# A tanh recurrence on one core: the passes on the high halves of the targets first, those on the low halves last

**Profile.** The page is one execution under the profiler, slowest core; times in us unless marked ns, Lnnn a source line. Parts: engine busy times, 40 slices in busy tenths (PEclk is TensorE's granted clock), DMA queues, the critical chain, the costliest instruction groups (busy, mean ns, idle before and its releaser), DMA issues.

```text
span 878.7 us, 11070 instructions
## 1 busy us (share of the span) xinstructions
PE 863.3 (98%) x4055; PEld 409.2 (47%) x4055; DVE 677.3 (77%) x745; ACT 724.6 (82%) x1000; POOL 6.8 (1%) x20
## 2 busy tenths in 40 slices
PE   6999999999999999999999999999999999999997
PEld 4544444444445444444445444444444544444444
DVE  6597778778797777777887778778778787777885
ACT  4479989898787988989787898989878798898983
POOL 3000000000000000000000000000000000000000
PEclk9799999999999999999999999999999999999998
DMA  3000000000000000000000000000000000000000
GB/s 129 1 1 1 1 1 1 1 25 1 1 1 12 1 1 1 1 1 24 1 1 1 13 1 0 1 1 1 1 1 0 5 9 1 1 1 1 1 1 13
DMA packets 6365, 5.63 MB, mean 6 GB/s; under 512 B 412, under 2 KB 6312, under 8 KB 6312
## 3 DMA queue, kind: packets, MB, share of 16 engines
q1 hardware_dynamic: 6144, 4.92, 1.8%
q10 hardware_dynamic: 168, 0.01, 0.0%
HBM read 3.88 MB, written 1.05 MB: 6 GB/s over the span
## 4 chain that ended last, share of the span: by engine, by line
PE 95%; DVE 3%; ACT 1%; DMA 1%; issue 0%; SPq 0%
PE ps L183 92%; PE ps L365 1%; ACT tgt L456 1%; DVE t_lo L592 1%; DMA x_rows<-in_r_x_dram 1%; PE ps L276 1%; PE ps L285 1%; DVE t_hi L590 0%; PE ps L316 0%; DVE row_max L495 0%; DVE tgt L586 0%; DVE t_lo L516 0%; DVE g L620 0%; ACT u_sb L409 0%; DVE row_up L501 0%
## 5 line engine op out<-in xcount | busy, mean ns | idle before, releaser
L456 ACT ACTIVATE tgt<-ps,bias,back 128x512 f32<-128x512 f32 x624 | 468.8, 774 | 109.7 <-PE ps L183 108.6
L592 DVE SCALAR_TENSOR_TENSOR t_lo<-tgt,t_hi 128x1024 f16<-128x1024 f32 x312 | 382.2, 1225 | 164.2 <-ACT t_hi L467 156.7
L183 PE MATMUL ps<-t_lo,w_hi 128*128 128x512 f16 x1264 | 480.2, 380 | 0.8 <-DVE t_lo L592 0.7
L183 PE MATMUL ps<-t_hi,w_hi 128*128 128x512 f16 x1264 | 480.2, 380 | 0.0
L183 PE MATMUL ps<-t_hi,w_lo 128*128 128x512 f16 x1264 | 480.0, 380 | 0.0
L183 PEld LDWEIGHTS ps<-t_lo,w_hi 128*128 128x128 f16 x1264 | 124.0, 98 | 151.0 <-DVE t_lo L592 1.7
L183 PEld LDWEIGHTS ps<-t_hi,w_lo 128*128 128x128 f16 x1264 | 123.7, 98 | 150.0 <-issue 1.1
L183 PEld LDWEIGHTS ps<-t_hi,w_hi 128*128 128x128 f16 x1264 | 123.7, 98 | 147.7 <-issue 0.8
L590 DVE TENSOR_SCALAR t_hi<-tgt 128x1024 f16<-128x1024 f32 x217 | 149.0, 687 | 5.7 <-ACT tgt L456 5.3
L456 ACT ACTIVATE tgt<-u_sb,bias 128x512 f32<-128x512 f32 x206 | 136.2, 710 | 0.1
L609 DVE SCALAR_TENSOR_TENSOR g<-tgt,g 128x1024 f32<-128x1024 f32 x99 | 120.6, 1218 | 1.3 <-ACT tgt L456 1.3
(11 more groups left out here) (68 smaller groups left out, 134.6 us busy)
## 6 DMA issues: line engine op xcount, KB each, us to landing
x_rows<-in_r_x_dram SPq DMA_DIRECT2D x4, 512.0 KB, 3.4
w_rows<-in_L_rec_Ws_dram SPq DMA_DIRECT2D x5, 256.0 KB, 5.6
out_dram<-y_sb SPq DMA_DIRECT2D x4, 256.0 KB, 2.2
w_in_rows<-in_L_rec_W_in_dram SPq DMA_DIRECT2D x1, 256.0 KB, 4.3
head_rows<-in_L_rec_W_head_dram SPq DMA_DIRECT2D x1, 128.0 KB, 5.6
b_head_all<-in_L_rec_b_head_dram SPq DMA_DIRECT2D x1, 64.0 KB, 5.2
w_scale<-in_L_rec_scales_dram ACTq DMA_DIRECT2D x1, 2.5 KB, 3.3
bias_rows<-in_L_rec_b_in_dram ACTq DMA_DIRECT2D x1, 1.0 KB
```

Source lines behind the costliest of these rows:

```text
L183: last = nc.tensor.matmul(out, w[:, k, cols], v[:, k, :], start=(start and k == 0 and i == 0), stop=(k == HB - 1 and i == len(ops) - 1), s ...
L456: nc.scalar.activation(tgt[l][:, parity, o, :], source, ACT.Tanh, bias=bias[:, 1 + l, o:o + 1], scale=scale).then_inc(tanh_done[l], 1)
L592: nc.vector.scalar_tensor_tensor(out=t_lo[l][:, parity], in0=t, scalar=T_UP[w], in1=t_hi[l][:, parity], op0=ALU.mult, op1=ALU.subtract).th ...
```

**Old kernel.**

| what | value |
|---|---|
| time, median of 3 runs | 881.0 us (880.99 to 881.02) |
| time of the profiled execution | 880.46 us |
| its span | 878.7 us |
| TensorE (PE) busy | 863.3 us, 98% of the span |
| VectorE (DVE) busy | 677.3 us, 77% |
| ScalarE (ACT) busy | 724.6 us, 82% |
| chain that ended last, by engine | PE 95%, DVE 3%, ACT 1% |
| granted TensorE clock, 0 to 30 us, 30 to 60 us, 60 to 860 us | 0.89, 0.94, 1.00 |
| the passes from 29.41 to 33.68 us | 0.43 us from start to start |

**Reference program.**

```python
x_emb = x @ W_in.T + b_in
Wsc = Ws * scales[:, None, None]
h0 = jnp.zeros((L, x.shape[0], H), x.dtype)
def step(h, _):
    pre = jnp.concatenate([x_emb[None], h[:-1]], axis=0)
    tgt = jnp.tanh(jnp.einsum('lbi,loi->lbo', pre, Wsc) + bs[:, None, :])
    return 0.5 * h + 0.5 * tgt, None
h_final, _ = jax.lax.scan(step, h0, None, length=30)
y = h_final[-1] @ W_head.T + b_head
```

**Change tried.** Each product now makes its passes on `t_hi` first (four for one output half) and its passes on `t_lo` last (two). Ahead of the first it waits for the high half alone, and ahead of the first pass on `t_lo` for the low half. The products that feed the first layer (`product_t0`, `product_u`) are reordered in the same way; `product_t0` keeps its wait. Count, operands and width of the passes stay. Each of the 312 products and each of the four `product_u` gets more waits on semaphores.

```diff
--- before.py
+++ after.py
@@ -176,18 +176,17 @@
         def flat(ap):
             return ap.rearrange("p a b -> p (a b)")
 
-        def passes_of_half(out, weights_hi, weights_lo, moving_hi, moving_lo, o, k, start):
+        def passes_hi(out, weights_hi, weights_lo, moving_hi, o, k, start):
             cols = slice(o * P, (o + 1) * P)
-            ops = [(weights_hi, moving_lo), (weights_hi, moving_hi), (weights_lo, moving_hi)]
-            for i, (w, v) in enumerate(ops):
-                last = nc.tensor.matmul(out, w[:, k, cols], v[:, k, :], start=(start and k == 0 and i == 0),
-                                        stop=(k == HB - 1 and i == len(ops) - 1), skip_group_check=True)
-            return last
-
-        def passes(out, weights_hi, weights_lo, moving_hi, moving_lo, o, start):
-            for k in range(HB):
-                last = passes_of_half(out, weights_hi, weights_lo, moving_hi, moving_lo, o, k, start)
-            return last
+            nc.tensor.matmul(out, weights_hi[:, k, cols], moving_hi[:, k, :], start=(start and k == 0), stop=False,
+                             skip_group_check=True)
+            nc.tensor.matmul(out, weights_lo[:, k, cols], moving_hi[:, k, :], start=False, stop=False,
+                             skip_group_check=True)
+
+        def pass_lo(out, weights_hi, moving_lo, o, k):
+            cols = slice(o * P, (o + 1) * P)
+            return nc.tensor.matmul(out, weights_hi[:, k, cols], moving_lo[:, k, :], start=False, stop=(k == HB - 1),
+                                    skip_group_check=True)
 
         def folds_until(n):
 
@@ -292,15 +291,21 @@
                     for k in range(HB):
                         if o == 0 and c == 0:
                             pe.wait_ge(w_lo_done[0], k + 1)
-                        last = passes_of_half(ps[:, SETUP_BANK + o, :], a_hi, a_lo, xT_hi, xT_lo, o, k, True)
+                        passes_hi(ps[:, SETUP_BANK + o, :], a_hi, a_lo, xT_hi, o, k, True)
+                    for k in range(HB):
+                        last = pass_lo(ps[:, SETUP_BANK + o, :], a_hi, xT_lo, o, k)
                     last.then_inc(t0_mm, 1)
 
             def product_u(c):
                 for o in range(HB):
+                    for k in range(HB):
+                        if o == 0:
+                            pe.wait_ge(t0_hi_done, HB * c + k + 1)
+                        passes_hi(ps[:, SETUP_BANK + o, :], w_hi[:, 1], w_lo[:, 1], t0_hi, o, k, True)
                     for k in range(HB):
                         if o == 0:
                             pe.wait_ge(t0_done, HB * c + k + 1)
-                        last = passes_of_half(ps[:, SETUP_BANK + o, :], w_hi[:, 1], w_lo[:, 1], t0_hi, t0_lo, o, k, True)
+                        last = pass_lo(ps[:, SETUP_BANK + o, :], w_hi[:, 1], t0_lo, o, k)
                 last.then_inc(u_mm, 1)
 
             pe.wait_ge(ident_ready, 1)
@@ -345,14 +350,19 @@
 
             def layer(l, n):
                 w, parity = n % WAVES, n % 2
-                pe.wait_ge(split_done[l - 1], n + 1)
+                pe.wait_ge(hi_part[l - 1], n + 1)
                 if w in FOLD:
                     pe.wait_ge(folded[l], folds_until(n))
                 for o in range(HB):
                     if n > 0 and w not in FOLD:
                         pe.wait_ge(tanh_done[l], HB * (n - 1) + o + 1)
-                    passes(ps[:, Z_BANK[l] + o, :], w_hi[:, l], w_lo[:, l], t_hi[l - 1][:, parity],
-                           t_lo[l - 1][:, parity], o, w == 0).then_inc(mm_done[l], 1)
+                    for k in range(HB):
+                        passes_hi(ps[:, Z_BANK[l] + o, :], w_hi[:, l], w_lo[:, l], t_hi[l - 1][:, parity], o, k, w == 0)
+                    if o == 0:
+                        pe.wait_ge(split_done[l - 1], n + 1)
+                    for k in range(HB):
+                        last = pass_lo(ps[:, Z_BANK[l] + o, :], w_hi[:, l], t_lo[l - 1][:, parity], o, k)
+                    last.then_inc(mm_done[l], 1)
 
             def head(c):
                 for k in range(HB):
```

**After the run.** New time over old: 0.9983, so close to no change.

| | before | after |
|---|---|---|
| time, median of 22 runs | 880.85 us | 878.93 us |
| ratio, 95% interval | | 0.9983 (0.9975 to 0.9991) |
| time of the profiled execution | 880.46 us | 879.70 us |
| its span | 878.7 us | 877.9 us |
| TensorE busy | 863.3 us | 862.2 us |

By the ratio the change makes the kernel 0.17% faster, 1.5 us; its interval, 0.0009 to 0.0025 of 881 us, is 0.8 to 2.2 us. The medians differ by more, 1.92 us or 0.22%, and the means by less, 1.42 us: five of the 22 runs before took 878.0 us, 2.9 us under the median, and one of the 22 after took 876.1 us, 2.8 us under its own. The two profiled executions are only 0.76 us apart.

The account below looks back on a forecast made before the run. TensorE was taken to bound the kernel almost from end to end; pauses of 0.25, 0.56 and 0.43 us sum to 1.24 us off 881.0 us, likeliest 879.75 us, a gain within 0.2%, widened by the clock at the start; unlikely slowdown to 932 us.

Parts of the forecast that it names:

- The steady part gives nothing: Steady part: nothing to win, since a product that may start earlier still finds TensorE busy with the one ahead.
- The three pauses: TensorE's waits for a low half: 0.25 us in first product_u, 0.56 at end of fill, 0.43 ahead of last product.
- The sum of 1.24 us: The three pauses added up, 0.14% of 881.0 us, giving 879.75 us as the likeliest time.
- the 0.2% that was given as the limit without help from the clock: Whole kernel: a gain over 0.2% would need the clock's shift at the start as well as the three pauses.
- The strongest way to the other side: Each new wait inside a product drains TensorE's pipeline: 0.380 us a pass, 312 times 0.164 us, 51 us; given little chance.
- The clock at the start: Passes around 30 us run at half clock, 0.43 us apart; if its rise moves, some gain or lose 0.22 us each.

**Why the prediction was right, and what its sum leaves open.**

**The steady part gives nothing: right.** It was said that a product which may start earlier finds TensorE busy with the one ahead of it. From the transposes of the second chunk's rows to those of the fourth's it is 421.75 us before and 421.74 us after the change. With the new order in the steady part alone it is 421.74 us too, and the kernel took 880.75 us against 880.86 us.

**The three pauses: right, and they are the main cause.** TensorE waited for a low half in three places on the path that sets the end: 0.25 us in the first product_u, 0.56 us at the end of the pipeline's fill, 0.43 us ahead of the last product. All three are gone after the change, and at these three places the changed kernel's trace gains 0.25, 0.56 and 0.43 us on the other. What covers each wait are the four passes on the high half, 0.86 us: the first pass on the low half follows them after 0.216 us. With the new order in the fill alone the kernel took 879.61 us, 1.25 us less, and its interval (0.9979 to 0.9997) leaves out a ratio of 1; with it in the last product alone it took 880.11 us, 0.75 us less, which its interval (0.9981 to 1.0002) doesn't tell from nothing.

**The sum of 1.24 us, for a likeliest time of 879.75 us: inside the interval, but read from one trace.** By the ratio the gain is 1.5 us, with 0.8 to 2.2 us as its interval, and 1.24 us lies in it. The medians differ by 1.92 us, 0.22%, which is a little over the 0.2% that was given as the limit without help from the clock. The term that was fixed too firmly is the pause at the end of the fill: 0.56 and 0.55 us in two traces of the kernel before, but 0.14, 0.19, 0.23 and 0.36 us in four other traces with the old order there, whose start lagged by about 1 us and whose half clock lasted beyond 35 us. In an execution like those the three pauses sum to 0.8 to 1.0 us. The other two are firm in all six traces that have them, 0.23 to 0.25 us and 0.42 to 0.44 us. So the pauses can't account for more than 1.24 us; what the medians show beyond that, 0.7 us or more, isn't shown to belong to the change.

**What those 0.7 us are not, and what they can be.** They are not the steady part (421.74 against 421.75 us in the traces). Nor are they a better clock in the last head that came with the last pause's going: with the new order in the fill alone the pause was there and the second half of the head ran at the full clock all the same, 1.57 us against 2.43 us in the kernel before. With six added passes in the idle time ahead of the head, both orders had it at 1.57 us in their traces, and the medians were still 2.05 us apart. In that pair the two traces, 1.90 us apart, show the rest: the pauses make 1.1 us, the clock near 30 us makes 1.66 us, and a later start of the new order takes 0.85 us back. There the half clock (1.2 GHz) lasted 10.2 us in the old order and 6.8 us in the new. Whether the new order favours the short stretch is open: 6.8 us in two of the four traces with the new order in the fill, 10.2 us in the other two and in all six with the old order. In the trace of the changed kernel itself it lasted 10.2 us, so there the clock at the start gave nothing. With eight passes left out in the steady part of both orders the medians were 1.29 us apart, but one of the two lies between two groups of runs, so this pair decides nothing.

**The strongest way to the other side, that a wait inside a product drains the pipeline (932 us): it did not come about.** The added waits cost nothing that the trace shows, since passes on either side of one stay 0.216 us apart. The Trainium skill, in "TensorE: Matmul & The Clock Gate", "Architectural detail: the array is 16× 32×32, not 1× 128×128", says that TensorE's queue can pull weight loads ahead of matmuls that are still running; the trace agrees: in the changed kernel the weight load for a pass on the low half starts at 400.54 us, together with the last pass on the high half, which runs for 0.38 us, and the pass on the low half starts 0.21 us later.

**The clock at the start, named as what widens the range: right.** The way from the first column products to the first pass behind the second ones took 11.7 to 11.9 us in eight traces and 10.26 us in the two with the short half clock, 1.4 to 1.7 us less and so more than the three pauses together. In the kernel before the passes behind the column products ran at the half clock (1.2 GHz) until 33.7 us, in the changed kernel until 35.0 us, and with eight passes left out of it until 32.2 us. The Trainium skill, in the same page, "What's actually happening", says that the clock's control runs free and doesn't start anew with a kernel, so that the moment of a change varies from run to run. The ten traces, of nine programs, have the return to the full clock anywhere between 32.2 and 35.6 us; the only two of one program, the kernel before, have it at 33.7 us both, so a spread from run to run of one kernel is not shown here.

**What to carry to other kernels.**

Splitting a wait and doing first what is ready pays only where the engine really stood idle: sum the idle time in front of the instructions that will move (0.8 us in the page's group here, 1.24 us from start to start), and that sum bounds what the order can give by itself. In a part where the engine is full, the same edit in nearly 300 products moved the median by 0.11 us, within the noise. Before a remainder of a few tenths of a us is explained, look at a second trace, and compare means, medians and the interval: here a later start and the clock moved single executions by 1 us and more, the same pause was 0.56 us in one trace and 0.14 us in another, and the gain was 1.4 us by the means and 1.9 us by the medians.

**What the runs showed of the hardware.**

The page counted 0.8 us of idle time for pauses that are 1.24 us from start to start: it gives 0.40 us for the pause of 0.56 us and 0.27 us for that of 0.43 us, since the modelled end of a pass (0.38 us) lies 0.16 us behind the moment at which the next could start (0.216 us).

The clock fell in or ahead of the last head at about 871.8 us in one trace and at 873.4 us in two, and not until the head's end in the other seven. TensorE stood idle for about 1.5 us ahead of the head's first half in the three where it fell, but also in five of the seven others; in the remaining two six added passes filled that time to 0.2 us. A head at the half clock took 2.43 to 2.83 us in place of 1.57.

Leaving out eight passes of a full TensorE, 1.73 us by their spacing, took 1.28 us off the median in the old order and 0.68 us in the new one, although the steady part was shorter by the full 0.43 us a chunk in the trace of the old order. The runs scatter by more than that: those of the old order lie in two groups, about 880.2 and 878.5 us.
